# Local attention: the products for the next chunk's queries and keys are issued ahead of the first half's contexts, and their copies are split around an exponential

**Trace summary.** One profiled execution on the slowest core, in us unless ns is written; L12 is line 12 of the kernel. 1 busy time (PEld: TensorE's weight loads), 2 busy tenths in 40 slices (PEclk: granted clock), 3 DMA queues, 4 the chain that ended last, 5 costly groups with the idle time before them and its releaser, 6 DMA issues. The chain is left out here.

```text
span 1780.0 us, 32925 instructions
## 1 busy us (share of the span) xinstructions
PE 1479.7 (83%) x10128; PEld 891.6 (50%) x10128; DVE 1404.2 (79%) x2680; ACT 1200.5 (67%) x1981; POOL 1100.4 (62%) x756
## 2 busy tenths in 40 slices
PE   3988898888889995888898888988888858888866
PEld 2444444444444442555554555555555526666653
DVE  4788888887878774988888988889888845777767
ACT  3555555555555554888788888788888737877754
POOL 3555555555555554978787887878787835444400
PEclk8999999899999997778888888788888869999988
DMA  4565555555566668555555555555555532222003
GB/s 131 145 189 176 160 160 176 161 161 165 173 177 180 192 192 200 134 149 147 129 147 135 148 148 143 137 146 135 145 148 148 137 90 77 71 71 71 25 1 95
DMA packets 274965, 245.46 MB, mean 138 GB/s; under 512 B 22688, under 2 KB 244896, under 8 KB 274848
## 3 DMA queue, kind: packets, MB, share of 16 engines
q1 hardware_dynamic: 274848, 244.04, 49.5%
HBM read 159.54 MB, written 84.41 MB: 137 GB/s over the span
## 5 line engine op out<-in xcount | busy, mean ns | idle before, releaser
L991 POOL TENSOR_TENSOR s_z<-s_a,s_dtb 128x1024 f32<-128x1024 f32 x256 | 596.3, 2367 | 9.0 <-DMA s_dtb<-dt 9.0
L1016 PE MATMUL s_U<-s_dtx,s_bd 32*128 32x256 f32 x2048 | 334.4, 450 | 104.0 <-DVE s_h L1182 71.2
L328 POOL TENSOR_TENSOR m_hid<-m_hb,m_cb 128x512 f32<-128x512 f32 x128 | 201.6, 1576 | 277.7 <-DVE m_hb L681 277.7
L1167 DVE TENSOR_TENSOR s_a<-s_h,s_dA 128x512 f32<-128x512 f32 x512 | 328.0, 683 | 34.5 <-ACT s_dA L1106 33.8
L1016 PEld LDWEIGHTS s_U<-s_dtx,s_bd 32*128 32x128 f32 x2048 | 199.7, 208 | 210.7 <-DVE s_h L1182 120.7
L1182 DVE TENSOR_TENSOR s_h<-s_a,s_U 128x512 f32<-128x512 f32 x460 | 294.7, 683 | 0.1
L1106 ACT ACTIVATE s_dA<-s_z 128x512 f32<-128x512 f32 x512 | 286.3, 592 | 12.2 <-DVE s_a L1167 6.2
L1098 ACT ACTIVATE s_z<-s_z 128x1024 f32<-128x1024 f32 x256 | 267.0, 1043 | 5.7 <-POOL s_z L991 5.7
L550 ACT ACTIVATE m_sl<-m_gu 128x512 f32<-128x512 f32 x144 | 85.7, 595 | 225.9 <-PE m_gu L386 225.6
L1060 PE MATMUL s_Y<-s_h,s_cd 128*32 128x256 f32 x2048 | 186.4, 528 | 0.2 <-DVE s_h L1182 0.2
L385 PE MATMUL m_gu<-m_xnT,m_gate_w 128*128 128x512 f32 x288 | 160.4, 640 | 0.0
(11 more groups left out here) (182 smaller groups left out, 2592.5 us busy)
## 6 DMA issues: line engine op xcount, KB each, us to landing
m_cb<-cs SPq DMA_DIRECT2D x64, 512.0 KB, 8.5
bcd<-m_bcd SPq DMA_DIRECT2D x32, 1024.0 KB, 12.2
s_dtb<-dt SPq DMA_DIRECT2D x256, 128.0 KB, 2.9
s_dtx<-dtx SPq DMA_DIRECT2D x128, 128.0 KB, 3.0
s_bd<-bcd SPq DMA_DIRECT2D x128, 128.0 KB, 3.1
s_cd<-bcd SPq DMA_DIRECT2D x256, 64.0 KB, 2.8
G<-m_G SPq DMA_DIRECT2D x16, 512.0 KB, 3.0
xc<-m_xc SPq DMA_DIRECT2D x16, 512.0 KB, 11.5
```

The lines of the kernel that those rows point to most:

```text
L328: pool.tensor_tensor(hid[:, s], hb[:, s], cb[:, p, j], ALU.mult).then_inc(hid_ok.sem, 1)
L991: pool.tensor_tensor(z[:, t % ZR].rearrange("p (n d) -> p n d", n=4), a16[:], dtb[:, j % RING, t % 4].unsqueeze(1).broadcast_to([P, 4, DI] ...
L1016: mm = pe.matmul(U[:, t % 2, n // 2, n % 2 * DI:(n % 2 + 1) * DI], bd[r, s, q, n % 2 * P:(n % 2 + 1) * P], dtx[r, s, q], start=True, stop= ...
L1167: v.tensor_tensor(a[:, at], h[:, (t - 1) % HR, at], dA[:, at], ALU.mult).then_inc(v_ok.sem, 1)
```

**Old kernel.**

| | before |
|---|---|
| median of 3 executions | 1781.98 us (1780.26 to 1786.59) |
| profiled execution, its own time | 1781.77 us |
| its span in the profile | 1780.0 us |
| DVE busy in 1600 to 1650 us | 37.70 of 50 us |
| ACT busy in 1600 to 1650 us | 38.72 of 50 us |
| PE busy in 1600 to 1650 us | 41.38 of 50 us |
| granted TensorE clock in 1600 to 1650 us | 1.00 |

**Task.**

```python
q = (x @ Wq).reshape(*lead, S, num_heads, hd)
k = (x @ Wk).reshape(*lead, S, num_heads, hd)
v = (x @ Wv).reshape(*lead, S, num_heads, hd)
scores = jnp.einsum('...qhe,...khe->...hqk', q, k) * scale
attn = jax.nn.softmax(scores, axis=-1)
ctx = jnp.einsum('...hqk,...khe->...qhe', attn, v)
return x + ctx.reshape(*lead, S, D) @ Wo
...
chunks = x.reshape(B, nC, CHUNK, D)
chunks = _mha_residual(chunks, Wq_l, Wk_l, Wv_l, Wo_l, NUM_HEADS)
summaries = chunks.mean(axis=2)
global_ctx = _mha_residual(summaries, Wq_g, Wk_g, Wv_g, Wo_g, NUM_HEADS)
enhanced = chunks + global_ctx[:, :, None, :]
```

**Patch.** TensorE issues the products for the next tile's queries and keys directly behind the values of the second half, and the contexts of the first half come after them. ScalarE copies the queries in front of the second half's exponential and the keys behind it; before, both copies followed that exponential. No instruction is added or taken away, and no size changes.

```diff
--- before.py
+++ after.py
@@ -1474,11 +1474,11 @@
                     mm.then_inc(tp.sem, 1)
                 if has_main(kk):
                     values(k, 1, w[:, 2])
-                    contexts(k, 0)
                 if has_front(kk):
                     pe.wait_ge(xnT_ok.sem, xnT_ok.at(k1))
                     queries_keys(k1, chunk_of(xnT, k1), w[:, 0], w[:, 1])
                 if has_main(kk):
+                    contexts(k, 0)
                     if not has_front(kk):
                         pe.wait_ge(ch_ok.sem, ch_ok.at(k, 0))
                     project(k, 0, w[:, 3])
@@ -1548,12 +1548,14 @@
                 act.wait_ge(sub_ok.sem, sub_ok.at(k, hf + 1))
                 act.activation(e[:, hf], e[:, hf], ACT.Exp, scale=SC).then_inc(ex_ok.sem, 1)
 
-            def queries_keys(k1, nc_):
+            def queries(k1, nc_):
                 act.wait_ge(q_ps.sem, q_ps.at(k1))
                 for j in range(4):
                     ins = act.activation(qm[:, 0:nc_, j], Sq[:, 0:nc_ * CH].rearrange("p (c q) -> p c q", q=CH),
                                          ACT.Copy, scale=jmask[:, j:j + 1])
                 ins.then_inc(qm_ok.sem, 1)
+
+            def keys(k1, nc_):
                 act.wait_ge(k_ps.sem, k_ps.at(k1))
                 for g in range(G):
                     a = slice(32 * g, 32 * g + 32)
@@ -1578,16 +1580,20 @@
                     act.activation(chunk_of(xnT, k1), TB[:], ACT.Copy).then_inc(xnT_ok.sem, 1)
                 if has_main(kk):
                     values(k, 1)
+                if has_front(kk):
+                    queries(k1, 2 * HC)
+                if has_main(kk):
                     exponentials(k, 1)
                 if has_front(kk):
-                    queries_keys(k1, 2 * HC)
+                    keys(k1, 2 * HC)
                 if has_sum(kk):
                     front_norm(k + 2)
                 if has_front(kk):
                     values(k1, 0)
 
             in_pairs(act, MCH, -2, body, tail=3)
-            queries_keys(MCH, HC)
+            queries(MCH, HC)
+            keys(MCH, HC)
             values(MCH, 0)
             exponentials(MCH, 0)
```

**Effect.** The kernel now needs 1.2% less time.

The changed kernel takes 1761.04 us (median of 4 runs, 1759.47 to 1763.64) against 1781.94 us before (4 runs, 1780.26 to 1786.59). The ratio is 0.9878, 95% interval 0.9853 to 0.9903: 1.2% faster. The profiled execution took 1759.71 us, with a span of 1757.9 us.

A forecast was written before the change was run, and what follows sets the result against it. The prediction took a ring through ScalarE to set the 15.23 us pass, with the second half's contexts limiting the gain to 1.25 us. Fifteen passes give 15 x 1.25 = 19 us, so 1782 - 19 = 1763 us, range 1757 to 1773.

The forecast's parts named there:

- an idle stretch of ScalarE: Attention loop, before the second exponential: ScalarE idles 1.45 us a pass, which the queries' copy was to fill.
- the ring: Attention loop: order set through ScalarE, the keys' copy releasing the next scores 0.10 us later; pass 15.23 us.
- The products must be there early: TensorE, behind the values: query products take 1.12 us, ready at about 1577.0, before ScalarE is free at 1577.5.
- 1.25 us: Gain a pass: next scores follow the second half's contexts, ending at 1583.36, and start near 1583.4 instead of 1584.66.
- the two limits: What the next scores must follow: keys' copy ending at 1583.3, second half's contexts ending at 1583.36.
- The contexts of the first half could slip without loss: TensorE: these contexts slip to about 1577.9 to 1578.7; their reader starts at 1578.83 anyway, 0.1 us of slack.
- The second half's exponential could slip as well: ScalarE: this exponential comes about 1.0 us later, at no cost, as VectorE turns it only at 1581.3.
- The wait that stays: VectorE, before the scores: of its 1.8 us wait a pass, some 0.6 us should remain.
- The strongest way to the other side: Denser TensorE lowers the clock to 0.8: pass 1.25 us longer than before, kernel about 1801 us; chance of slower overall 0.05.
- its 10 us of TensorE work on the ring: Clock case: about 10 us of TensorE work lie in the ring and would take 2.5 us more at 0.8.
- ScalarE's steps: ScalarE in a pass: queries' copy 1577.5 to 1579.9, exponential to 1581.0, keys' copy to 1583.3 instead of 1584.56.
- the forecast for ScalarE's order alone: Follow-up with TensorE's order put back: keys' copy ends 10.0 us in, pass about 14.9 us, kernel about 1777 us.

**Why the prediction was right.**

The forecast was 1763 us, with a range of 1757 to 1773, and the kernel takes 1761.04 us.

**Main cause, as forecast: an idle stretch of ScalarE, on the ring that sets the loop, was filled with work that had stood behind it.** The ring is the chain of waits that leads from one pass's scores round to the next pass's. Before, ScalarE waited 1.45 us a pass for VectorE's subtraction of the second half, then did the exponential, the queries' copy and the keys' copy in a row, and the next scores waited for the last of them. After, the queries' copy runs in that idle stretch. The keys' copy ends 8.77 us into the pass instead of 10.35, the scores start at 9.14 instead of 10.45, and the pass shrinks from 15.23 to 13.92 us in the mean. Over the attention loop this is 19.5 us (252.7 to 233.2 us from the first queries' copy to the last), of 20.9 us between the medians; the other 1.4 us are less than either kernel's executions differ among themselves (4.2 and 6.3 us). The ring was right: in the kernel before, an extra addition of 0.39 us on VectorE, ahead of the second half's turning, changed nothing (1782.33 us, ratio 0.9993, 0.9981 to 1.0006), since the scores waited for the keys' copy anyway.

**The products must be there early, and that alone is worth nothing.** The forecast had the query products ready before ScalarE came free, thanks to TensorE's new order. They end 2.93 us into the pass and the copy starts at 3.17. With TensorE's order alone the kernel took 1782.38 us (ratio 1.0003, 0.9993 to 1.0014): the products lay finished while ScalarE, whose order was the old one, idled for its 1.45 us. With ScalarE's order alone it took 1774.56 us, since the copy then waited 0.98 us for the products; that is 7.0 us of loop time. The Trainium skill, "PSUM — Partial Sum Buffer", section "Engine vs sequencer instructions", says that the queues of ScalarE and VectorE are strictly first in, first out, and that matmuls keep their program order; by that rule a finished product cannot be taken up until its turn comes, and the idle ScalarE of the run with TensorE's order alone agrees.

**The gain was rightly taken as 1.25 us, not as the whole 1.45 us.** The forecast let the scores follow the second half's contexts, which hang on VectorE's chain and which the change does not move. In the changed kernel the keys' copy ends 8.77 us into the pass and the contexts 9.21, and the scores, which start at 9.14 while the last contexts drain, go with the contexts. An extra addition on VectorE, ahead of the second half's turning, that was free before now costs 5.1 us (kernel 1767.07 us). Extra copies on ScalarE that start the keys' copy 1.04 us later lengthen the pass by only 0.75 us (kernel 1775.6 us). So about 0.3 us a pass of what ScalarE won are not used: the ring now runs through VectorE. The number alone does not show this understanding, since in the forecast's sums the two limits nearly met: the keys' copy was to end 9.1 us into the pass and the contexts 9.15, and either gives 1.25 us.

**The contexts of the first half could slip without loss.** The forecast had them end 0.1 us ahead of their reader. They end 4.49 us into the pass, and their reader starts at 4.62, exactly as before (1578.83 - 1574.21). The slack was small but held: their move, in the run with TensorE's order alone, cost nothing.

**The second half's exponential could slip as well.** The forecast had it about 1.0 us later, yet in time for VectorE, which turns its result. It starts 5.45 us into the pass instead of 4.74, which is 0.71 later, and ends at 6.56; the turning starts at 7.17, against 7.11 before. With ScalarE's order alone it came later still, at 6.57, and VectorE waited 0.42 us for it.

**The wait that stays.** Some 0.6 us a pass of VectorE's wait for the scores were to remain; it is 0.52.

**The clock did not fall.** The strongest way to the other side was a lower clock under a denser TensorE, with 1801 us. TensorE went from 41.38 to 45.21 us busy in 50, and the granted clock stayed at 1.00, there and over the whole stretch from 1480 to 1680 us. The price that the forecast put on this way is not tested: its 10 us of TensorE work on the ring have no row behind them. On the chain from the keys' copy to VectorE's next maxima stand only the scores, 2.02 us; the whole pass held 12.6 us of TensorE work (41.38 / 50 x 15.23). The page of the kernel before also has one slice of the scan at 0.6, below the 0.7 to 0.8 that the forecast named.

**Sizes that were off, without harm.** ScalarE's steps were added up by their durations, one behind the other, which put the keys' end at 9.1 us into the pass; it is 8.77. Neighbours on ScalarE can overlap. Before, four queries' copies of 0.68 us each filled 2.40 us, not 2.72, so each of three borders saved (2.72 - 2.40) / 3 = 0.11 us. At the three borders that the sum crossed (values' copy to queries' copy, to exponential, to keys' copy) the overlap in the changed kernel is 0.13, 0.16 and 0.16 us, and slightly longer instructions take a part of it back. The Trainium skill, "ScalarE: Activation LUTs", section "What ACT_TABLE_LOAD costs", states an overlap of about 93 ns between back-to-back activations. The queries' copies come near it, with 0.11 us; the four keys' copies do not overlap at all (four of 0.59 us fill 2.37), and the measurement decides. The same slip made the forecast for ScalarE's order alone too small, 5 us against the 7.0 measured: there the keys' copy is on the ring, each border counts, and the pass came to 14.77 us instead of about 14.9. In the changed kernel it did not matter, as the contexts hold the scores.

**What to carry to other kernels.**

Where engines have fixed orders of work, look on the ring for an engine that idles with other ring work queued behind the wait, and ask whether that work's input can be there in time; the reordering may need two engines at once, and its halves, tried alone, may show nothing or little (here 0 and 7.0 of 19.5 us). Bound the gain by the next chain that comes to the same place, not by the idle time removed: here 1.30 us a pass of 1.45 idle and 1.58 won by the keys' copy. To learn which engine holds the ring, put a small useless operation into each engine's chain: an engine whose delay shows in full is on it, one whose delay shows in part had some time to spare, and after a change that works it may be another engine's.

**What the runs showed that was not expected.**

- ScalarE got a new wait that costs nothing. It reaches the normalisation of the tile after next before GpSimd has its scale ready:

```profile
ACT a_e L1549 <- DVE a_e L1616: 17.3, 15, 3.5
ACT a_xn L1570 <- POOL a_rstd L1414: 13.0, 13, 1.5
```

  These are waits of ScalarE from 1500 to 1705 us in the changed kernel (us in all, times, longest). The 13.0 us in front of `a_xn` did not exist before; those in front of the exponentials fell from 46.5 us (29 times, 1500 to 1725 us) to 17.3. The new wait stands behind the keys' copy, and ScalarE still idles 0.88 to 0.95 us later in front of the next exponential, so it holds nothing up.
- The queries' copies take 0.715 us in the middle instead of 0.679, and the second half's exponential 1.11 us instead of 1.06, in their new places. They now run beside VectorE's subtraction and what follows it; whether that is the reason was not tested.
- A ScalarE copy of 0.30 us put ahead of the keys' copy made it start only 0.15 us later, two copies that together lasted 1.20 us made it start 1.04 us behind their own start, and an addition of 0.39 us on VectorE moved the next instruction by 0.34 us: what a short instruction cost its queue here was less than its duration in the trace.
- The time at which the attention phase began varied between profiled runs from 1470.8 to 1481.2 us, with the same code ahead of it. This is half as much as the whole gain; the distance between two instructions of the same phase repeated within 0.4 us where nothing on the ring had changed (252.7, 252.9 and 253.1 us).
